# Row maxima of the first head searched in the token stage of a transformer block

## The chip, the cores and the metric

The kernel runs on one core of a Trainium2 chip. The metric is device time in microseconds, the median of several runs; lower is better. The engines are TensorE (PE, with its weight loads PEld), VectorE (DVE), ScalarE (ACT), GpSimd (POOL) and SyncE (SP), which issues most DMAs. Each engine executes its own instructions in order, and waits on semaphores that other engines and DMAs count up.

## The reference

One transformer block over x of 4096 tokens by 512 features, in fp32, with attention and a gated feed-forward net beside each other:

```python
xn  = layernorm(x)
# attention: 16 heads of 32 features, causal, scores over sqrt(32)
Q, K, V = split(xn @ W_attn.T)        # 8 of each head's 32 features of Q and K are
                                      # swapped and weighted by w_rec / w_std
att = softmax(mask(Q @ K.T / sqrt(32))) @ V @ W_proj.T
# feed-forward: weights rounded to fp8, one scale per column
ffn = ((silu(xn @ gate * gs) * (xn @ up * us)) @ down) * ds      # 512 -> 1536 -> 512
out = x + att + ffn
```

## The kernel before

fp32 products are made from 16-bit parts: a high part, a low part, and three products of them, or two where the weights are exact.

**Token stage** (`token_phase`, L50 to L613). Eight tiles of 512 tokens. For each, PE makes eight blocks of 128 features of q and k (L249), four blocks of v (L254), then 12 steps of gate and up (L268; step i makes 128 of the 1536 features, 8 products of 512 columns for gate and 8 for up), then four blocks of down (L291), between which it transposes the next tile's normalised rows (L227). ACT and DVE take q and k out in two parts (L346, L464), SP stores them to a DRAM scratch (L176) and v beside them (L181). In a gate/up step ACT computes silu (L362), DVE multiplies with up (L505), ACT makes the high part (L366) and DVE the low part (L511). Gate and up have two PSUM banks each; the other four serve transposes (`turn`) and accumulators (`acc`), which are idle in gate/up. PE waits in step i for what step i-2 left. Tile 0 and tile 7 are written out, tiles 1 to 6 are a hardware loop on each engine (L172, L305, L401, L610). While tile 0 runs, ACT and DVE also convert the feed-forward weights through a staging buffer `stage`, which is then free.

**Attention stage** (`attention_phase`, L749 on). It starts when the token stage has ended on all engines. Softmax needs a bound on each query's scores before the exponential. So a search goes ahead of each head: 34 batches, each of four products that fill four PSUM banks (128 queries x 512 keys each), and one reduction over them by DVE (`pe_search` L831, `dve_search` L878; most batches are "rows", L850 and L883, on operands of 32 rows in four row groups, from copies of k and q in `k_rep` and `q_rep`). A last reduction (L899), a transpose on PE (L903) and a negation (L910) give the shift, which a DMA (L916) writes as row 97 of q. A head has 72 slots (pairs of key blocks by a tile of 512 queries): in each, PE makes the scores of the next slot (`score_step` L1021, in two banks), ACT the exponentials (L1226), POOL the low part of the probabilities (L985), PE the product with V of three slots ago (`product_step` L1042). The search of the next head is spread over these slots: batches 0 and 1 of head h+2 stand in slots 68 and 69 of head h, batches 2 and 3 in slots 0 and 2 of head h+1, and so on to slot 63 (`batch_slots` L686). In the loop only one set of four banks serves it, so PE's next batch waits for DVE's reduction.

The loop runs seven times over two heads; heads 14 and 15 are written out behind it, and the output projection is woven into head 15 with the weights `w_proj`.

**Opening of the attention stage.** The whole search of head 0 goes ahead of everything, over two sets of banks in turn (`search_set` L827). Ahead of it DVE, POOL and ACT split the projection weights (L1131 to L1146, L972, L1245), which ACT loads (L1242) into the buffer of the probabilities. POOL fills constants, the rows of ones in `k_sb` first (L964), and PE waits for all eight of these memsets (L1012). SP issues, in order: ten loads of copies for head 0, ten for head 1, then for each of both heads three early loads of q, three of k, six late loads, one of V, and then it waits for the shift. PE makes four batches of head 1 in all before it enters the loop at slot 3:

```python
            for c in range(NBATCH):
                pe_search(pe, first, c)
            pe_turn(pe, first)
            for k in range(BEGIN_SLOT, NPAIR):
                for c in batches_at(k):
                    pe_search(pe, search_base(0, 1), c)
```

## Time and profile before

| | |
|---|---|
| median of 3 runs | 2915.86 us (2914.91 to 2916.21) |
| profiled execution, span | 2921.34 us, span 2919.5 us |
| mean granted clock of TensorE | 0.961 |
| busy in the span: PE, DVE, ACT, POOL | 2577.7, 1673.2, 1562.3, 1393.8 us |
| first instruction of the attention stage | 834.45 us |
| PE's first score, and its slot 3 | 929.20, 935.21 us |

All later rows come from the one profiled execution; times of rows count from its span's start. Busy shares are means over stages with different limits, so the rows below are taken by stage. L with a number is the line in the kernel before.

### The profile page before, as it was taken

To read this page: it belongs to the slowest core of one execution; us is meant where nothing else is said; L and a number is where in the kernel's file an instruction comes from. 1 tells how busy PE (TensorE), PEld (TensorE's weight loads), DVE (VectorE), ACT (ScalarE), POOL (GpSimd) and SP (SyncE) were. 2 spreads that over 40 slices of the span, in tenths; PEclk is the share of its full clock that TensorE was granted. 3 is DMA by queue.
4 is the path that set the end of the run, shared out by engine and by line. 5 is a ranking of instruction groups with operands and counts; after the bars stand their busy time and mean duration, and the time that the engine had idled before them with its cause. 6 is when DMAs were issued, how large, how long until landed. Compare 5 with 4: busy or idle time off the path is not lost.

```text
span 2919.5 us, 56945 instructions
## 1 busy us (share of the span) xinstructions
PE 2577.7 (88%) x19865; PEld 1125.8 (39%) x19888; DVE 1673.2 (57%) x1320; ACT 1562.3 (54%) x2830; POOL 1393.8 (48%) x846
## 2 busy tenths in 40 slices
PE   4899999999945999999999899899899899996685
PEld 1344444444412344344344344344343443442232
DVE  6633333333258766766666667667667567662543
ACT  4422222222201776777777677677677677764332
POOL 1000000000011776777768677678678677775443
PEclk9999999999976999999999999999999999998888
DMA  7211011101132122121221221221211212203433
GB/s 274 76 58 58 13 44 57 57 15 42 58 85 42 47 68 52 42 77 35 59 73 32 63 65 43 63 53 48 67 48 53 69 35 59 63 18 109 145 126 116
DMA packets 167461, 190.33 MB, mean 65 GB/s; under 512 B 94540, under 2 KB 112460, under 8 KB 167196
## 3 DMA queue, kind: packets, MB, share of 16 engines
q1 hardware_dynamic: 162284, 173.97, 19.9%
q10 hardware_dynamic: 4912, 12.87, 1.4%
q8 instruction: 161, 2.64, 0.4%
q14 instruction: 104, 0.85, 0.1%
HBM read 110.91 MB, written 75.76 MB: 64 GB/s over the span
## 4 chain that ended last, share of the span: by engine, by line
PE 44%; DVE 12%; issue 8%; POOL 3%; ACT 3%; DMA 1%; ACTq 0%; SPq 0%; POOLq 0%
PE scores_out L1033 14%; DVE row_max L883 10%; PE scores_out L1074 10%; PE scores_out L1062 9%; PE search L850 5%; ACT probs L1226 3%; POOL probs_low L985 2%; PE search L868 2%; PE search L873 1%; PE search L1121 1%; POOL parts L1006 1%; DVE row_max L887 1%; PE scores_out L1038 1%; DVE row_max L893 1%; PE scores_out L1056 1%
## 5 line engine op out<-in xcount | busy, mean ns | idle before, releaser
L1226 ACT ACTIVATE probs<-scores_out 128x512 f32<-128x512 f32 (+3 forms) x2304 | 1242.1, 561 | 605.7 <-PE scores_out L1033 355.8
L985 POOL TENSOR_TENSOR probs_low<-probs 128x1024 f16<-128x1024 f32 (+2 forms) x768 | 1296.3, 1703 | 544.7 <-ACT probs L1226 521.4
L883 DVE TENSOR_REDUCE row_max<-search 128x4 f32<-128x2048 f32 x434 | 995.2, 2293 | 352.7 <-PE search L850 352.7
L1033 PE MATMUL scores_out<-q_sb,k_sb 97*64 97x512 f16 (+3 forms) x4608 | 849.5, 375 | 92.8 <-ACT probs L1226 64.6
L1033 PEld LDWEIGHTS scores_out<-q_sb,k_sb 97*64 97x64 f16 x4608 | 271.1, 108 | 614.3 <-ACT probs L1226 399.1
L1074 PE MATMUL scores_out<-probs,v_parts 128*64 128x512 bf16 (+3 forms) x3072 | 452.1, 364 | 0.0
L1062 PE MATMUL scores_out<-probs,v_sb 128*64 128x512 f32 (+1 forms) x1536 | 416.7, 596 | 0.0
L964 POOL MEMSET k_sb<- 1x4096 f16 x2 | 7.0, 3506 | 739.4 <-POOLq L51 739.3
L268 PE MATMUL tok_ps<-xt_part,gate_up 128*128 128x512 f16 x1536 | 333.9, 379 | 4.6 <-DVE fuse L505 2.8
L1074 PE MATMUL scores_out<-probs_low,v_parts 128*64 128x512 f16 (+3 forms) x1536 | 302.1, 354 | 0.0
L850 PE MATMUL search<-attn_part,parts 32*128 32x512 f16 x1736 | 175.4, 394 | 88.8 <-DVE row_max L883 63.8
L268 PEld LDWEIGHTS tok_ps<-xt_part,gate_up 128*128 128x128 bf16 x1536 | 149.7, 98 | 187.5 <-DVE fuse L505 5.6
L505 DVE SCALAR_TENSOR_TENSOR fuse<-tok_ps,up_scale,gate 128x512 f32<-128x512 f32 x96 | 72.1, 751 | 253.3 <-PE tok_ps L268 243.5
L1074 PEld LDWEIGHTS scores_out<-probs,v_parts 128*64 128x64 f16 x3072 | 170.9, 111 | 76.3 <-issue 3.2
L291 PE MATMUL tok_ps<-down,fuse_part 128*128 128x512 bf16 x745 | 168.0, 379 | 14.3 <-DVE fuse_part L511 13.5
L249 PE MATMUL tok_ps<-xt_part,w_qk_sb 128*128 128x512 f16 x768 | 169.6, 381 | 8.8 <-DVE qk_part L464 7.3
L362 ACT ACTIVATE gate<-tok_ps,gu_scale_sb 128x512 f32<-128x512 f32 x96 | 65.8, 686 | 186.7 <-PE tok_ps L268 186.7
L1121 PE MATMUL search<-w_proj_sb,attn_part 128*128 128x512 f16 x384 | 102.4, 425 | 53.3 <-DVE attn_part L1177 44.4
L850 PEld LDWEIGHTS search<-attn_part,parts 32*128 32x128 f16 x1736 | 43.9, 91 | 252.7 <-DVE row_max L883 192.3
L346 ACT ACTIVATE qk_part<-tok_ps,feat 128x512 f16<-128x512 f32 x64 | 44.0, 688 | 154.9 <-PE tok_ps L249 146.1
L1074 PEld LDWEIGHTS scores_out<-probs_low,v_parts 128*64 128x64 f16 x1536 | 97.2, 108 | 74.9 <-POOL probs_low L985 7.5
L1038 PE MATMUL scores_out<-mask_kq,ident 128*64 128x128 bf16 x1024 | 123.5, 224 | 0.0
(141 smaller groups left out, 1844.3 us busy)
## 6 DMA issues: line engine op xcount, KB each, us to landing
out_scratch<-out_sb SPq DMA_DIRECT2D x120, 256.0 KB
qk_scratch<-qk_part SPq DMA_DIRECT2D x128, 128.0 KB, 2.0
v_scratch<-v_rows SPq DMA_DIRECT2D x32, 512.0 KB, 2.6
attn_part<-qk_scratch SPq DMA_DIRECT2D x32, 512.0 KB
v_sb<-v_scratch SPq DMA_DIRECT2D x16, 1024.0 KB, 10.7
parts<-out_scratch SPq DMA_DIRECT2D x32, 512.0 KB
k_sb<-qk_scratch SPq DMA_DIRECT2D x96, 128.0 KB, 2.5
q_sb<-qk_scratch SPq DMA_DIRECT2D x48, 224.0 KB, 3.7
```

The costliest lines, as they stand in the source:

```text
L249: mm = nc.tensor.matmul(acc[n % 2][:, :], w_qk[:, n // CC, wp, c, f * P:(f + 1) * P], xt_part[:, xp, c, :], **edge)
L268: mm = nc.tensor.matmul(gu[k][i % 2][:, :], gate_up[:, k, c, i * P:(i + 1) * P], xt_part[:, part, c, :], start=(c == 0 and part == 0), sto ...
L291: mm = nc.tensor.matmul(acc[n % 2][:, :], fuse_part[:, part, i, b * P:(b + 1) * P], down[:, i, :], start=(i == 0 and part == 0), stop=(i = ...
L850: mm = nc.tensor.matmul(banks[:, x, :], q_rep[b][tile, g * P:(g + 1) * P], k_rep[b][tile, j * QT:(j + 1) * QT], start=True, stop=True)
L883: ins = nc.vector.reduce_max(row_max[:, g * TB:(g + 1) * TB, j], banks[:, :, :], AX.X)
L985: nc.gpsimd.tensor_tensor(probs_low[:, buf, 0:width], probs[:, n % NP_BUF, 0:width], probs_high[:, n % NP_BUF, 0:width, 1], ALU.subtract)\
L1033: mm = nc.tensor.matmul(bank[h:h + 2 * D, 0:width], k_sb[s][0:ROWS + 1, j * P + h:j * P + h + 2 * D], q_sb[s][0:ROWS + 1, i * QT + q0:(i + ...
L1038: mm = nc.tensor.matmul(bank[h:h + 2 * D, 0:P], keep["ident16"][:, h:h + 2 * D], keep["mask_kq"][:, :], start=False, stop=True)
L1062: mm = nc.tensor.matmul(bank[HALVES[x]:HALVES[x] + 2 * D, q0:QT], v_sb[s][:, j, :], probs[:, n % NP_BUF, col:col + width], start=first_pai ...
L1074: mm = nc.tensor.matmul(bank[HALVES[x]:HALVES[x] + 2 * D, q0:QT], v_parts[s][:, j, at:at + 2 * D], rhs, start=first_pair and part == 0 and ...
L1121: mm = nc.tensor.matmul(search[m % 2][:, :], attn_part[:, i % 2, ap, c, b * P:(b + 1) * P], w_proj[:, wp, c, :], start=(c == 0 and p == 0) ...
L1226: nc.scalar.activation(probs[:, n % NP_BUF, col:col + width], scores[m % BANKS][:, 0:width], ACT.Exp, scale=EXP_SCALE).then_inc(exp_done, 1)
```

## The change

The search of head 0 moves into gate/up of token tiles 1 to 7. When tile t's q and k are stored, SP loads k of head 0 (four copies) and four blocks of 128 queries back, into the staging buffer; PE makes a batch behind a gate/up step, into the four banks of `turn` and `acc`, and DVE reduces it behind its work of that step. Tile 1 has 3 batches (those of tile 0 among them), tile t then t+1, 36 in all, 8 of them on the diagonal (products of 128 to 512 columns, four mask products and four reductions); they stand behind steps 2 to 10. For this the token loop is unrolled on SP, PE and DVE. PE waits for the reductions before the down products.

In the attention stage the search of head 0 and its loads fall away, PE waits for seven memsets, turns the maxima, makes the scores of slots 0 to 3, waits for the late loads of head 0, and then makes the four batches of head 1 in one row. SP's order is: early loads of head 0, the shift, V of head 0, copies for head 1, late loads of head 0, the loads of head 1, and last `w_proj`. The projection weights are split in head 14: DVE's reduction behind slot 3, POOL's all-reduce behind slot 4, DVE's factors behind slot 9, ACT's copy behind slot 11, DVE's split behind slot 13.

```diff
+def first_batches(t):
+
+    if t == 0:
+        return []
+    return ([(0, 0)] if t == 1 else []) + [(t, j) for j in range(t + 1)]
...
+        staged = stage[:, :, :].rearrange("p k i -> p (k i)").bitcast(F16)
+        k_rep = staged[:, 0:T]
+        q_rep = [staged[:, T + b * P:T + (b + 1) * P] for b in (0, 1)]
+        row_max = keep["row_max"]
...
-        ps = [ctx.enter_context(nc.psum_tensor(f"tok_ps{n}", [P, QT], F32)) for n in range(8)]
+        search_ps = ctx.enter_context(nc.psum_tensor("turn_acc", [P, TILES, QT], F32))
+        ps = [search_ps[:, n, :] for n in range(TILES)]
         turn = ps[0:2]
         acc = ps[2:4]
...
-        gu = [ps[4:6], ps[6:8]]
+        gu = [[ctx.enter_context(nc.psum_tensor(f"gate_up_ps{k}{n}", [P, QT], F32)) for n in (0, 1)] for k in (0, 1)]
...
+        searches = [first_batches(t) for t in range(NT)]
+        searched = lambda t: sum(len(s) for s in searches[:t])
+        search_step = lambda t, m: 2 + m * (IT - 2) // len(searches[t])
+        searches_at = lambda t, i: [m for m in range(len(searches[t])) if search_step(t, m) == i]
...
-            with sp.Fori(0, NT) as t:
+            for t in range(NT):
...
+                sp.wait_ge(qk_saved[0], ((t + 1) * (NQK // 2) + 1) * 32)
+                if t == 0:
+                    sp.wait_ge(slab_cast, NPRE)
+                    sp.wait_ge(slab_peak, 2 * CC)
+                if t >= 2:
+                    sp.wait_ge(search_ready, searched(t))
+                sp.dma_start(k_rep[:, t * QT:(t + 1) * QT], scratch["qk"][1, 0, 0:D, t * QT:(t + 1) * QT]
+                             .unsqueeze(0).broadcast_to([TILES, D, QT])).then_inc(rep_in[t % 2], 16)
+                for x in range(TILES):
+                    r = t * TB + x
+                    sp.dma_start(q_rep[t % 2][x * D:(x + 1) * D, :],
+                                 scratch["qk"][0, 0, 0:D, r * P:(r + 1) * P]).then_inc(rep_in[t % 2], 16)
...
+            nc.gpsimd.memset(row_max[:, :, :], MASKED).then_inc(const_done, 1)
...
+            def search(t, m):
+                r, j = searches[t][m]
+                done = searched(t) + m
+                if m == 0:
+                    pe.wait_ge(v_ready, t * TB + TB)
+                if j == r:
+                    pe.wait_ge(rep_in[r % 2], (r // 2 + 1) * COPIES)
+                elif j == 0:
+                    pe.wait_ge(rep_in[t % 2], (t // 2 + 1) * COPIES)
+                if done > 0:
+                    pe.wait_ge(search_used, done)
+                for x in range(TILES):
+                    rows, width = slice(x * D, (x + 1) * D), (x + 1) * P if j == r else QT
+                    mm = nc.tensor.matmul(search_ps[:, x, 0:width], q_rep[r % 2][rows, :],
+                                          k_rep[rows, j * QT:j * QT + width], start=True, stop=j < r)
+                for x in range(TILES) if j == r else ():
+                    mm = nc.tensor.matmul(search_ps[:, x, x * P:(x + 1) * P], keep["ident16"][:, :],
+                                          keep["mask_qk"][:, :], start=False, stop=True)
+                mm.then_inc(search_ready, 1)
...
+                    for m in searches_at(t, i):
+                        search(t, m)
+                if not first:
+                    pe.wait_ge(search_used, searched(t + 1))
...
-            with pe.Fori(1, NT - 1) as t:
+            for t in range(1, NT - 1):
...
+            def search_max(t, m):
+                r, j = searches[t][m]
+                if searched(t) + m == 0:
+                    dve.wait_ge(const_done, 6)
+                dve.wait_ge(search_ready, searched(t) + m + 1)
+                if j < r:
+                    ins = nc.vector.reduce_max(row_max[:, r * TB:(r + 1) * TB, j], search_ps[:, :, :], AX.X)
+                else:
+                    for x in range(TILES):
+                        ins = nc.vector.reduce_max(row_max[:, r * TB + x, DIAG:DIAG + 1],
+                                                   search_ps[:, x, 0:(x + 1) * P], AX.X)
+                ins.then_inc(search_used, 1)
...
+                    for m in searches_at(t, i):
+                        search_max(t, m)
...
+PEAK_SLOT, FACTOR_SLOT, W_HIGH_SLOT, W_SPLIT_SLOT = 3, 9, 11, 13
...
-        w_raw = probs[:, :, :].rearrange("p b q -> p (b q)")[:, 0:CC * C]
...
+        w_raw = parts[:, 0, :, :].rearrange("p k q -> p (k q)")
...
-            dve.wait_ge(search_used, base["chunk"] + NBATCH)
+            if base is not first:
+                dve.wait_ge(search_used, base["chunk"] + NBATCH)
...
-            nc.gpsimd.memset(row_max[:, :, :], MASKED).then_inc(filled, 1)
...
-            pool.wait_ge(peak_ready, 1)
-            nc.gpsimd.partition_all_reduce(w_peak[:, 1:2], w_peak[:, 0:1], P,
-                                           bass.bass_isa.ReduceOp.max).then_inc(peak_all, 1)
...
+                if n == PEAK_SLOT + 1:
+                    pool.wait_ge(peak_ready, 1)
+                    nc.gpsimd.partition_all_reduce(w_peak[:, 1:2], w_peak[:, 0:1], P,
+                                                   bass.bass_isa.ReduceOp.max).then_inc(peak_all, 1)
...
-            pe.wait_ge(filled, 8)
-            for c in range(NBATCH):
-                pe_search(pe, first, c)
+            pe.wait_ge(filled, 7)
             pe_turn(pe, first)
-            for k in range(BEGIN_SLOT, NPAIR):
-                for c in batches_at(k):
-                    pe_search(pe, search_base(0, 1), c)
...
+            pe.wait_ge(early_loaded[0], LOADS)
             for x in (0, 1):
                 score_step(0, 0, x)
             for n in range(PV_LAG):
-                slot(0, n)
+                slot(0, n, searching=False)
+            pe.wait_ge(late_loaded[0], LOADS)
+            for k in (*range(BEGIN_SLOT, NPAIR), *range(PV_LAG)):
+                for c in batches_at(k):
+                    pe_search(pe, search_base(0, 1), c)
...
-            dve.wait_ge(w_in, 16)
...
-            dve.wait_ge(filled, 3)
-            for c in range(NBATCH):
-                dve_search(dve, first, c)
             dve_max(dve, first)
...
+                if n == PEAK_SLOT:
+                    dve.wait_ge(w_in, 16)
+                    nc.vector.tensor_reduce(w_peak[:, 0:1], w_raw, AX.X, ALU.max, apply_absolute_value=True)\
+                        .then_inc(peak_ready, 1)
+                if n == FACTOR_SLOT:
+                    dve.wait_ge(peak_all, 1)
+                    nc.vector.tensor_scalar(w_factor[:, 1:2], w_peak[:, 1:2], 1e-30, 1.0 / W_TOP,
+                                            ALU.max, ALU.mult).then_inc(w_step, 1)
+                    dve.wait_ge(w_step, 1)
+                    nc.vector.reciprocal(w_factor[:, 0:1], w_factor[:, 1:2]).then_inc(w_step, 1)
+                    nc.vector.tensor_tensor(w_factor[:, 2:3], w_factor[:, 1:2], keep["v_scale"][:, :], ALU.mult)\
+                        .then_inc(w_step, 1)
+                if n == W_SPLIT_SLOT:
+                    dve.wait_ge(w_high, 1)
+                    nc.vector.scalar_tensor_tensor(out=w_proj[:, 1, :, :].rearrange("p c f -> p (c f)"),
+                                                   in0=w_raw, scalar=w_factor[:, 0:1],
+                                                   in1=w_proj[:, 0, :, :].rearrange("p c f -> p (c f)"),
+                                                   op0=ALU.mult, op1=ALU.subtract).then_inc(w_split, 1)
...
-            act.dma_start(w_raw.rearrange("p (c f) -> p c f", c=CC),
-                          a["w_proj"].rearrange("(c p) f -> p c f", p=P)).then_inc(w_in, 16)
-            act.wait_ge(w_step, 2)
-            nc.scalar.activation(w_proj[:, 0, :, :].rearrange("p c f -> p (c f)"), w_raw, ACT.Copy,
-                                 scale=w_factor[:, 0:1]).then_inc(w_high, 1)
-            act.wait_ge(w_split, 1)
...
-            convert_v(0, 16)
             LAG = PV_LAG + OUT_LAG
             for n in range(LAG):
                 for x in (0, 1):
                     exp_step(0, n, x)
+                if n == 0:
+                    convert_v(0, 16)
...
+                if n == W_HIGH_SLOT:
+                    act.wait_ge(w_step, 2)
+                    nc.scalar.activation(w_proj[:, 0, :, :].rearrange("p c f -> p (c f)"), w_raw, ACT.Copy,
+                                         scale=w_factor[:, 0:1]).then_inc(w_high, 1)
...
-                sp_load_copies(sp, b, b)
-            for b in (0, 1):
                 sp_load(sp, b, b, 0, slice(0, EARLY_Q), early_loaded)
                 sp_load(sp, b, b, 1, slice(0, EARLY_K), early_loaded)
+                if b == 0:
+                    sp_shift(sp, first)
+                    sp_load_v(sp, b, b)
+                    sp_load_copies(sp, 1, 1)
                 sp_load_late(sp, b, b)
-                sp_load_v(sp, b, b)
-            sp_shift(sp, first)
+            sp_load_v(sp, 1, 1)
+            sp.dma_start(w_raw.rearrange("p (c f) -> p c f", c=CC),
+                         a["w_proj"].rearrange("(c p) f -> p c f", p=P)).then_inc(w_in, 16)
...
+                        sp.wait_ge(w_split, 1)
```

## Rows read from the trace of the kernel before

**Rows 1.** Windows: length, busy (count) of PE, PEld, DVE, ACT, POOL; clock, DMA share, GB/s.

```profile
760.00:834.00 74.00, 70.92 (x328) 31.90 (x327) 21.66 (x33) 16.99 (x28) 0.00 (x0) 1.00 0.08 32
834.00:935.00 101.00, 32.49 (x297) 11.87 (x297) 85.98 (x51) 7.76 (x11) 15.16 (x12) 0.55 0.41 89
935.00:1036.00 101.00, 96.39 (x899) 41.46 (x897) 70.07 (x39) 73.87 (x138) 74.77 (x45) 0.98 0.15 44
```

**Rows 2.** Chain of waits in order of time, 820 to 960 us: start, length, what.

```profile
834.45 3.52 POOL k_sb L964
...
844.67 0.89 POOL v_parts L970
...
846.32 2.01 ACT w_proj_sb L1245
...
866.16 48.36 DVE row_max L883 x22
```

**Rows 3.** Timeline of PE, 925 to 936 us: start, busy, instruction, idle before.

```profile
925.62 0.61 PE L850 MATMUL search<-attn_part,parts 32*128 32x512 f16 x4 [0.46 <-DVE shift L910]
928.63 0.61 PE L850 MATMUL search<-attn_part,parts 32*128 32x512 f16 x4 [2.40 <-DVE row_max L883]
929.20 0.64 PE L1033 MATMUL scores_out<-q_sb,k_sb 97*64 97x512 f16 x2
...
935.21 0.64 PE L1033 MATMUL scores_out<-q_sb,k_sb 97*64 97x512 f16 x2
```

**Rows 4.** Timeline of DVE, 848 to 926 us.

```profile
848.35 2.35 DVE L1141 SCALAR_TENSOR_TENSOR w_proj_sb<-probs,w_factor,w_proj_sb 128x2048 f16<-128x2048 f32 x1 [2.01 <-ACT w_proj_sb L1245]
...
917.04 0.69 DVE L891 TENSOR_REDUCE row_max<-search 128x4 f32<-128x512 f32 x1 [0.27 <-PE search L873]
917.65 1.22 DVE L893 TENSOR_REDUCE row_max<-search 128x4 f32<-128x1024 f32 x1
...
925.20 0.28 DVE L910 TENSOR_SCALAR shift<-search 32x128 f16<-32x128 f32 x1 [0.38 <-PE search L903]
```

**Rows 5.** Timeline of SP's DMA issues, 844 to 926 us; the length is the issue's.

```profile
844.14 0.55 SPq L933 DMA_DIRECT2D attn_part<-qk_scratch  x1
...
856.07 1.36 SPq L922 DMA_DIRECT2D q_sb<-qk_scratch  x3
...
863.23 0.42 SPq L942 DMA_DIRECT2D v_sb<-v_scratch  x1
863.69 13.16 SPq L922 DMA_DIRECT2D q_sb<-qk_scratch  x3
...
925.50 0.64 SPq L916 DMA_DIRECT2D q_sb<-shift  x1
```

**Rows 6.** DMA to landing: k_sb (median, last number), then tiles q_sb, v_sb.

```profile
k_sb<-qk_scratch SPq DMA_DIRECT2D x12, 128.0 KB, 5.4
...
DMA to landing us min/median/max: 3.7/4.3/15.5
...
DMA to landing us min/median/max: 8.1/11.9/15.6
```

**Rows 7.** Chain of waits in the loop, around 1304 us.

```profile
1303.98 0.33 PE search L850 x4
1304.31 0.36 PE scores_out L1033 x2
```

**Rows 8.** The page's groups: mask product of the scores.

```profile
L1038 PE MATMUL scores_out<-mask_kq,ident 128*64 128x128 bf16 x1024 | 123.5, 224 | 0.0
```

**Rows 9.** Timeline of DVE in a gate/up step of token tile 5.

```profile
682.66 0.75 DVE L505 SCALAR_TENSOR_TENSOR fuse<-tok_ps,up_scale,gate 128x512 f32<-128x512 f32 x1 [2.10 <-PE tok_ps L268]
683.33 0.68 DVE L511 TENSOR_TENSOR fuse_part<-fuse,fuse_part 128x512 f16<-128x512 f32 x1
```

**Rows 10.** Timeline of DVE in head 14, about slots 4 and 15.

```profile
2522.86 2.29 DVE L883 TENSOR_REDUCE row_max<-search 128x4 f32<-128x2048 f32 x1 [1.04 <-PE search L850]
...
2540.17 2.29 DVE L883 TENSOR_REDUCE row_max<-search 128x4 f32<-128x2048 f32 x1 [1.93 <-PE search L850]
```

More of the change, by code:

```diff
@@ L299, in tile @@
                             transposes(t + 1, c)
-            pe.wait_ge(const_done, 5)
+            pe.wait_ge(const_done, 6)
             for c in range(CC):
@@ L609, in _ @@
             tile(0, first=True)
-            with dve.Fori(1, NT - 1) as t:
+            for t in range(1, NT - 1):
                 tile(t)
@@ L824, in attention_phase @@
         block = ctx.enter_context(nc.Block())
-        def search_set(base, c):
-            return other_ps if base is first and c % 2 else search_ps
         def pe_search(pe, base, c):
@@ L833, in pe_search @@
             b = base["buffer"]
-            banks = search_set(base, c)
+            banks = search_ps
             if c == 0:
                 pe.wait_ge(rep_early[b], base["copies"])
-                if base is not first:
-                    pe.wait_ge(shift_ready, base["head"])
+                pe.wait_ge(shift_ready, base["head"])
             if c == LATE_BATCH:
@@ L843, in pe_search @@
                 pe.wait_ge(late_loaded[b], base["loads"])
-            used = c - 1 if base is first else c
-            if used > 0:
-                pe.wait_ge(search_used, base["chunk"] + used)
+            if c > 0:
+                pe.wait_ge(search_used, base["chunk"] + c)
             if kind == "rows":
@@ L879, in dve_search @@
             kind, g, j = BATCHES[c]
-            banks = search_set(base, c)
+            banks = search_ps
             dve.wait_ge(search_ready, base["chunk"] + (c + 1))
@@ L950, in search_base @@
                     "head": it * 2 + ahead,
-                    "chunk": it * (2 * NBATCH) + ahead * NBATCH,
-                    "copies": it * COPIES + (ahead // 2 + 1) * COPIES,
+                    "chunk": it * (2 * NBATCH) + (ahead - 1) * NBATCH,
+                    "copies": it * COPIES + (ahead + 1) // 2 * COPIES,
                     "loads": it * LOADS + (ahead // 2 + 1) * LOADS,
@@ L1078, in product_step, with slot @@
                 mm.then_inc(pv_done, 1)
-            def slot(it, n, last=False):
+            def slot(it, n, last=False, searching=True):
                 head, k = divmod(n, NPAIR)
                 ahead = searched_in(head, k)
-                base = search_base(it, ahead) if not last or ahead == 1 else None
+                base = search_base(it, ahead) if searching and (not last or ahead == 1) else None
                 scored = n + 1 < NIT or not last
@@ L1424, in build @@
             "v_scale": sb(ctx, "v_scale", [P, 1], F32),
+            "row_max": sb(ctx, "row_max", [P, NB, MAXIMA], F32),
         }
```

23 lines of the change are left out of this document (6 added, 17 removed).

## The prediction

> **What bounds the kernel now.** I began with three windows beside each other, each about as long as a token tile or a head [rows 1]: in the last token tile PE is busy 70.92 of 74 us, in the first head of the loop 96.39 of 101 us, and between them, from 834 to 935, only 32.49 of 101 us, at a granted clock of 0.55. In that stretch DVE is busy 85.98 us. So PE sets the time on both sides and DVE in the middle. The chain of waits says why [rows 2]: after the memsets and the split of the projection weights come 22 reductions of 48.36 us in one piece, 2.20 us each, with no gap; the reductions ahead of these and behind are of the same search. Then I read the PE timeline of the middle [rows 3]: the first score of head 0 starts at 929.20, and PE reaches slot 3, its loop, at 935.21. I count from S = 834.45, the first instruction of the attention stage [rows 2]: loop entry is S+100.8. The change is worth what it takes off that number, less what it adds to PE elsewhere.
>
> **Part 1, the new way to the loop.** The search of head 0 (34 batches) leaves this stretch, and so does the projection split. What is late next? Three things are followed on their own queue.
>
> POOL: its last memset still ends at 844.67+0.89 = 845.56 [rows 2]; the memset of the row maxima moves out, some 0.3 us, so S+10.8. PE waits for it before it turns the maxima. From the end of the reduction over the maxima to the end of the shift took 0.7 us, by the shift's row, which has 0.38 us of waiting and 0.28 us of work [rows 4]. The shift is ready at S+11.5. Its DMA was issued at 925.50 and the scores began at 929.20, 3.7 us later [rows 3, 5], so the first score comes at S+15.2 instead of S+94.8.
>
> SP: while it waits for the shift it issues only the six early loads, which land long before. Then stand in its queue the shift (0.64 us), V of head 0 (0.42), ten copies for head 1 (844.14 to 856.07 now, 11.93) and six late loads of head 0 (twice 1.36) [rows 5], which end at S+11.5+0.64+0.42+11.93+2.7 = S+27.2 if nothing stops the queue. But V does: the three loads issued behind it took 13.16 us and not 1.36, so 11.8 us were lost [rows 5]. That V took 15.6 us to land and the other one 8.1 [rows 6]; the new one starts in an emptier queue, so I take a stop shorter by those 7.5 us, 4.3 us (an estimate). Issue of the late loads ends at S+31.5, and with the 5.4 us to landing [rows 6] they are there at S+36.9. PE is made to wait for them before the search of head 1. The scores, exponentials and the V conversion of slots 0 to 2 fit in ahead of that.
>
> PE then has the four batches of head 1 that precede slot 3 in one row, with one PSUM set, each waiting for DVE to free it: 928.63-925.62 = 3.01 us from one to the next and 0.61 for the last [rows 3], 9.6 us in all. Loop entry: S+46.5, with DVE still at the fourth batch, as before. Gain 100.8-46.5 = **54.3 us**. Bounds: no stop at V and a landing of 3.7 give S+40.5 (6 us better); the full stop of 11.8 and the worst landing, 15.5 (q_sb) [rows 6], give S+64.1 (18 us worse). I take the middle reading because V was slow only with other loads ahead of it. The clock is low on entry in both kernels: cost 0, within 2 us either way, since PE was as sparse before [rows 1].
>
> **Part 2, the search in the token stage.** It adds 36 batches, 28 of them full and 8 on the diagonal, to the gate and up steps 2 to 10 of tiles 1 to 7, where PE is the bound. PE executes them in order, so their whole PE time is added. In the loop, at full clock, a full batch takes 1304.31-1303.98 = 0.33 us [rows 7]: 28 x 0.33 = 9.2. A diagonal batch has four mask products more; the nearest, with weights of half the width, has a record of 224 ns that overlaps its neighbours' [rows 8]. Between 0.05 and 0.22 each I take 0.10, the middle of the overlapping pairs: 8 x (0.33+0.40) = 5.8. Together **15.0 us**; from below 28 x 0.21 + 8 x 0.4 = 9 (the columns alone), from above, with the 0.61 of the half-clock record [rows 3], 28 x 0.61 + 8 x 1.5 = 29.
>
> The Trainium skill speaks against this ("TensorEngine Tiling (Array Packing)", Key Properties): changing the tiling mode drains TensorE. Here every batch of 32-row tiles stands between products of full height, so there are 72 changes. With the 175 ns that the skill gives for a drain ("TensorE: Matmul & The Clock Gate", Single matmul latency) the estimate is 12.6 us more. The row of 0.33 us [rows 7] stands between products of another tile shape too, so it holds both of its changes and leaves them 0.12 us: the trace bears out a third of it at most, and that third is in my sum.
>
> DVE is what hides the rest. A step of gate and up takes 3.45 us (2.10 idle, 0.67 to the next issue, 0.68) [rows 9]. A batch adds 2.20 us of DVE (48.36/22) [rows 2], and 0.33 to PE: DVE needs 0.67+0.68+2.20 = 3.55 of a step of 3.78. It fits with 0.2 us to spare in each of the steps that have a batch; tile 7 has 8 in a row of 9. A diagonal batch of four reductions, 128 to 512 wide, costs about 1280/2048 of that and four starts: between 0.61 (917.65-917.04, for 512 elements) [rows 4] x 2.5 = 1.5 and 2.2, no more than a full one. The maxima of a tile are done by step 10, before the down product needs the banks. The q and k copies of a tile are issued behind the last V store and have nearly three gate/up steps, some 9 us, to land; the loads of this kind that had a quiet queue took 3.7 to 5.4 [rows 6]. Cost 0; if they took the 15.5 of the worst row [rows 6] it would be 6 us for each of six tiles.
>
> The unrolled loop removes nothing: the DVE rows show a steady 3.45 us a step inside it, and the last tile, which is already written out, has the same PE share [rows 1, 9]. I cost it at 0, within 3 us either way. The memset moved to the head of the token stage runs on POOL before anything needs it: 0.
>
> **Part 3, the projection weights in head 14.** Their load is last in SP's opening queue and has some 1600 us. Moved into the loop are on DVE a reduction as wide as a search reduction (2.29 [rows 10]), three steps of single columns and the split (2.35 [rows 4]), on ACT the 2.01 us copy [rows 2], on POOL one all-reduce, which POOL's idle hides. DVE's idle before the batch behind slot 3 is 1.04 us and before the one behind slot 13 it is 1.93 [rows 10], so 1.25 and 0.4 remain; ACT's copy holds the exponentials that PE waits for, up to 2.01, I take 1.3; the small steps hide in what idle is left. SP waits for the split before the early sums' loads, and behind it queues one output store that PE does not need for two tiles. **3.0 us**, from 0 to the whole 2.29+2.35+2.01 = 6.7.
>
> **Sum.** -54.3 + 15.0 + 3.0 = **-36.3 us**. The profiled execution took 2921.34 us around its span of 2919.5; it becomes 2885.0, the span 2883. The median of the runs, 2915.86, lies 5.5 us below that execution, so I predict 2880 us. Its own range is 2868 to 2894, from the PE and queue bounds that can go together.
>
> **Rivals.**
> A. The late loads hold the entry longer: full stop behind V and slow landing, S+64. For it: the 13.16 us row. Against it: the queue is emptier. Gain 36.7, net -18.7: 2897. Chance 0.12.
> B. The PE price is the upper one (each batch, or each change of shape, costs its full record): 29 us rather than 15, net -22: 2894. The drain rule by itself gives 2892, the same case. Chance 0.12.
> C. The other side: DVE becomes the bound of the token stage. Place: the wait of PE for the previous batch's maxima, in order ahead of the next gate product. It decides once DVE needs more than PE's 3.78 us a step; at 3.55 the margin is 0.23. If the reductions were not overlapped at all, each batch would add its 2.2 us: 28 x 2.2 + 8 x 1.7 = 75 us, and -54.3+75+3 = +24: 2940. For it: the margin is thin, and PE and DVE share the set of banks. Against it: past the margin only the excess is paid, not the whole. Chance 0.06.
> D. The change doesn't do what it says: the entry is still late because something else of the opening (early loads, POOL's memsets) takes the place, and the gain equals what PE pays: 2916, no change. Against it: each of these ended before S+40 [rows 2, 5]. Chance 0.05.
> E. No stop at V and the projection work fully hidden: 54.3+6, minus 12: net -48, 2868. Chance 0.10.
>
> **Numbers.** Forecast 0.55. Faster by over 0.2% (5.8 us, about what a measurement of this kernel tells from none): forecast, A, B, E = 0.89; within: D, 0.05; slower: C, 0.06. The range holding 8 in 10 runs from E's far side to A's: 2862 to 2902.
>
> **What would show it.** The token tiles 1 to 7 longer by 1 to 3 us each, tile 7 by most, with PE still above 95% and no PE wait for the maxima; the first score some 15 us after the attention stage's start; PE idle until the late loads land, then four searches 3 us apart, and a loop entry 47 us in; head 14 longer by 3 us and the other heads unchanged. It is wrong if PE waits for DVE between gate/up steps, or if the wait for the late loads ends after S+50.

## The result and the profile after

The change makes the kernel faster, by less than half of what was forecast. Median before 2916.03 us (2914.91 to 2921.08, four runs), after 2899.28 us (2896.72 to 2901.76, four runs): ratio 0.9939, 95% interval 0.9922 to 0.9956, a gain of 16.8 us where 36.3 were forecast. The profiled execution after took 2896.72 us, span 2894.8, mean granted clock 0.966. The two spans differ by 24.7 us and not by 16.8, because the profiled execution before lay 5.3 us above its median and the one after 2.6 us below. The account below is made between the two traces.

| stretch | before | after | difference | forecast |
|---|---|---|---|---|
| span's start to the attention stage's first instruction | 834.45 | 851.40 | +16.95 | +15.0 |
| from there to the shift of head 1 | 200.97 | 150.95 | -50.0 | -54.3 |
| shift of head 1 to shift of head 14 | 1471.99 | 1468.24 | -3.75 | 0 |
| head 14: shift of head 14 to shift of head 15 | 116.06 | 132.78 | +16.7 | +3.0 |
| last shift to the end | 296.0 | 291.4 | -4.6 | 0 |
| sum | | | -24.7 | -36.3 |

The shifts are DVE's 16 records of L980 (L910 before). One line of the table is far off: head 14.

The windows of the kernel after: a stretch of the last token tile, the opening, head 14; columns as in [rows 1].

```profile
760.00:834.00 74.00, 72.47 (x356) 31.38 (x355) 37.38 (x41) 20.41 (x33) 0.00 (x0) 1.00 0.15 53
851.00:902.00 51.00, 6.77 (x41) 1.96 (x41) 7.74 (x6) 5.93 (x10) 15.49 (x10) 0.54 0.70 138
2470.00:2603.00 133.00, 109.62 (x999) 48.26 (x995) 87.02 (x49) 83.28 (x154) 85.16 (x51) 0.92 0.14 34
```

Beside [rows 1], the opening has shrunk from 101 to 51 us: DVE's 85.98 us have become 7.74, and the DMA share has risen from 0.41 to 0.70. The transfers are what is late next, as PE's rows below show. In the token stage PE still has 98% and DVE has risen from 21.66 to 37.38 of 74 us: the reductions went under the products. Head 14 holds 133.0-109.6 = 23 us of PE idle, with the clock at 0.92.

PE in the opening, timeline after (start, busy, instruction, idle before):

```profile
862.30 0.39 PE L973 MATMUL search<-ident,head_max 128*32 128x128 f32 x1 [12.62 <-POOL v_parts L1039]
865.11 0.64 PE L1096 MATMUL scores_out<-q_sb,k_sb 97*64 97x512 f16 x2 [2.42 <-DMA q_sb<-shift]
...
892.59 0.61 PE L919 MATMUL search<-attn_part,parts 32*128 32x512 f16 x4 [17.37 <-DMA k_sb<-qk_scratch]
...
901.63 0.61 PE L919 MATMUL search<-attn_part,parts 32*128 32x512 f16 x4 [2.40 <-DVE row_max L952]
902.18 0.64 PE L1096 MATMUL scores_out<-q_sb,k_sb 97*64 97x512 f16 x2
```

With S' = 851.40, the first score comes at S'+13.7, then PE waits 17.37 us for the late loads of head 0, makes four searches 3.01 us apart as in [rows 3], and enters slot 3 at S'+50.8. SP's issues in that stretch:

```profile
863.71 0.58 SPq L1012 DMA_DIRECT2D v_sb<-v_scratch  x1
864.33 3.38 SPq L1003 DMA_DIRECT2D attn_part<-qk_scratch  x1
...
876.27 1.59 SPq L992 DMA_DIRECT2D k_sb<-qk_scratch  x3
```

The stop behind V is in the 3.38 us of the next issue, where one such issue took 0.55 [rows 5]. The late loads' issue ended at 877.86, S'+26.5. The chain of waits (start, length, what) has the load that PE waits for land at 892.55, S'+41.1:

```profile
877.25 15.29 DMA k_sb<-qk_scratch
```

The token stage, PE and then DVE in tile 7:

```profile
811.42 0.40 PE L279 MATMUL turn_acc<-stage 32*128 32x512 f16 x4
811.75 3.63 PE L323 MATMUL gate_up_ps<-xt_part,gate_up 128*128 128x512 f16 x16
815.31 0.40 PE L279 MATMUL turn_acc<-stage 32*128 32x512 f16 x4
815.64 3.63 PE L323 MATMUL gate_up_ps<-xt_part,gate_up 128*128 128x512 f16 x16
```

```profile
812.79 2.29 DVE L520 TENSOR_REDUCE row_max<-turn_acc 128x4 f32<-128x2048 f32 x1
815.41 0.75 DVE L577 SCALAR_TENSOR_TENSOR fuse<-gate_up_ps,up_scale,gate 128x512 f32<-128x512 f32 x1 [0.33 <-PE gate_up_ps L323]
```

A step with a batch takes 815.64-811.75 = 3.89 us, 0.44 more than the 3.45 of [rows 9]. DVE has 0.33 us of idle left in it.

Head 14, PE's longest wait in the kernel after (engine, line waited for: us in total, times, longest):

```profile
PE scores_out L1137 <- POOL probs_low L1050: 11.0, 1, 11.0
```

POOL's timeline there says what stands between the low parts that PE waits for:

```profile
2485.39 1.68 POOL L1050 TENSOR_TENSOR probs_low<-probs 128x896 f16<-128x896 f32 x1 [1.69 <-ACT probs L1294]
2494.43 0.38 POOL L1068 PARTITION_ALL_REDUCE w_peak<-w_peak  x1 [7.35 <-issue]
2501.62 4.52 POOL L1050 TENSOR_TENSOR probs_low<-probs 128x384 f16<-128x384 f32 x3 [6.82 <-issue]
```

The all-reduce of 0.38 us has 7.35 us of nothing ahead of it and 6.82 us behind it, 14.5 us in which POOL makes no low part. "issue" means that no semaphore explains it. The view of line L1068 names what stands there, on POOL's sequencer (count, duration in ns, first and last start):

```profile
L1068 POOLq MODIFY_POOL_CONFIG  x2: 11/11/11, 2487.3 to 2487.3; - x2
```

The pair stands 7.1 us ahead of the all-reduce, and a second pair at 2494.8, 6.8 us ahead of the next low part. Each lasts under 0.1 us by its record; the time is behind it.

### The profile page after: what moved, and what is told of

It reads as the page before. It is cut to its first block, busy times and chain, and to the rows that moved or that the text cites. A ratio compares the mean times of both kernels' runs of the same rounds, so it can differ in the third digit from the quotient of the medians.

```text
span 2894.8 us, 56015 instructions
## 1 busy us (share of the span) xinstructions
PE 2574.8 (89%) x19808; PEld 1121.4 (39%) x19808; DVE 1672.0 (58%) x1340; ACT 1563.0 (54%) x2830; POOL 1395.6 (48%) x846
## 4 chain that ended last, share of the span: by engine, by line
PE 44%; DVE 10%; issue 7%; ACT 3%; POOL 3%; DMA 1%; SPq 1%; ACTq 0%; POOLq 0%
PE scores_out L1096 14%; PE scores_out L1137 10%; PE scores_out L1125 9%; DVE row_max L952 8%; PE search L919 5%; ACT probs L1294 3%; POOL probs_low L1050 2%; PE search L937 2%; PE search L1189 1%; PE search L942 1%; POOL parts L1075 1%; PE scores_out L1101 1%; DVE row_max L956 1%; DVE row_max L962 1%; PE search L926 1%
## 5 line engine op out<-in xcount | busy, mean ns | idle before, releaser
L952 DVE TENSOR_REDUCE row_max<-search 128x4 f32<-128x2048 f32 x420 | 963.1, 2293 | 377.6 <-PE search L919 377.6
L323 PE MATMUL gate_up_ps<-xt_part,gate_up 128*128 128x512 f16 x1536 | 342.3, 381 | 4.3 <-ACT gate L421 3.7
L919 PE MATMUL search<-attn_part,parts 32*128 32x512 f16 x1680 | 167.4, 388 | 71.9 <-DVE row_max L952 46.4
L323 PEld LDWEIGHTS gate_up_ps<-xt_part,gate_up 128*128 128x128 bf16 x1536 | 147.9, 98 | 186.3 <-issue 10.2
L577 DVE SCALAR_TENSOR_TENSOR fuse<-gate_up_ps,up_scale,gate 128x512 f32<-128x512 f32 x96 | 72.1, 751 | 195.0 <-PE gate_up_ps L323 186.0
L350 PE MATMUL turn_acc<-down,fuse_part 128*128 128x512 bf16 x768 | 170.5, 379 | 12.3 <-DVE fuse_part L583 12.3
L421 ACT ACTIVATE gate<-gate_up_ps,gu_scale_sb 128x512 f32<-128x512 f32 x96 | 65.9, 687 | 213.7 <-PE gate_up_ps L323 213.7
L304 PE MATMUL turn_acc<-xt_part,w_qk_sb 128*128 128x512 f16 x768 | 169.4, 381 | 8.6 <-DVE qk_part L536 7.1
L405 ACT ACTIVATE qk_part<-turn_acc,feat 128x512 f16<-128x512 f32 x64 | 44.0, 688 | 154.8 <-PE turn_acc L304 144.5
```

The source lines that it names most:

```text
L304: mm = nc.tensor.matmul(acc[n % 2][:, :], w_qk[:, n // CC, wp, c, f * P:(f + 1) * P], xt_part[:, xp, c, :], **edge)
L323: mm = nc.tensor.matmul(gu[k][i % 2][:, :], gate_up[:, k, c, i * P:(i + 1) * P], xt_part[:, part, c, :], start=(c == 0 and part == 0), sto ...
L350: mm = nc.tensor.matmul(acc[n % 2][:, :], fuse_part[:, part, i, b * P:(b + 1) * P], down[:, i, :], start=(i == 0 and part == 0), stop=(i = ...
L919: mm = nc.tensor.matmul(banks[:, x, :], q_rep[b][tile, g * P:(g + 1) * P], k_rep[b][tile, j * QT:(j + 1) * QT], start=True, stop=True)
L952: ins = nc.vector.reduce_max(row_max[:, g * TB:(g + 1) * TB, j], banks[:, :, :], AX.X)
```

## The experiments

Two theories of the miss in head 14. P: POOL reconfigures itself for the all-reduce and back, and each way costs about 7 us, whatever the operation. Rival R (W in the text of e1): head 14 is longer because of DVE's and ACT's added work on the projection weights. For the opening, L: the late loads hold the entry because they stand behind V and the copies; its rivals are named with each run. Times of runs are medians; before took 2916.3 us beside e1 to e4 and 2917.6 us beside e5 to e8.

### e1_plain_copy: no reconfiguration in head 14

```diff
-                    nc.gpsimd.partition_all_reduce(w_peak[:, 1:2], w_peak[:, 0:1], P,
-                                                   bass.bass_isa.ReduceOp.max).then_inc(peak_all, 1)
+                    nc.gpsimd.tensor_copy(w_peak[:, 1:2], w_peak[:, 0:1]).then_inc(peak_all, 1)
```

> The changed kernel with POOL's all-reduce over partitions in head 14 replaced by a plain copy of the same column on POOL (so the projection factor is each partition's own; left out: the maximum across partitions). All DVE and ACT work of the projection split stays in head 14. Theory P (POOL loses about 7 us ahead of the all-reduce and 7 us behind it, for which PE waits at the low part): the time from the shift before head 14 to the shift before head 15 falls from 132.8 to 118 to 120 us, the kernel loses 13 to 15 us, to about 2885. Rival W (the reduction, the copy and the split hold DVE and ACT): that stretch stays above 128 us and the kernel above 2894.

Measured: 2887.6 us, ratio to before 0.9896 [0.988, 0.9913]; head 14 took 120.10 us. POOL and PE in it:

```profile
2486.85 1.68 POOL L1050 TENSOR_TENSOR probs_low<-probs 128x896 f16<-128x896 f32 x1 [1.69 <-ACT probs L1293]
2488.72 0.19 POOL L1068 COPY w_peak<-w_peak 128x1 f32<-128x1 f32 x1 [0.19 <-DVE w_peak L1237]
2488.87 0.83 POOL L1050 TENSOR_TENSOR probs_low<-probs 128x384 f16<-128x384 f32 x1
```

```profile
2501.03 0.41 PE L1095 MATMUL scores_out<-q_sb,k_sb 97*64 97x512 f16 x2 [2.29 <-ACT probs L1293]
```

Both gaps are gone, and 132.78-120.10 = 12.7 us of the 16.7 with them: P holds, at the upper end of its 118 to 120 us; the kernel is 2.6 us above its 2885. R has the other 4.0 us. What the two parts are made of, the windows from shift to shift say, for before, after and e1:

```profile
2507.41:2623.47 116.06, 105.47 (x997) 46.09 (x998) 82.39 (x44) 81.48 (x154) 83.02 (x49) 0.99 0.15 39
2470.59:2603.37 132.78, 109.40 (x997) 48.26 (x998) 87.02 (x49) 83.28 (x155) 84.86 (x50) 0.92 0.14 34
2472.05:2592.15 120.10, 107.31 (x997) 46.95 (x999) 87.01 (x49) 83.31 (x155) 84.72 (x50) 0.96 0.15 37
```

PE makes the same 997 products in all three. From e1 to after they take 2.1 us longer and PE idles 10.6 us more, nearly the whole of its wait of 10.97: that is the 12.7. From before to e1 they take 1.8 us longer and PE idles 2.2 us more, and the waits say for whom, first before and then e1:

```profile
PE search L850 <- DVE row_max L883: 7.2, 5, 4.8
PE scores_out L1033 <- ACT probs L1226: 1.1, 4, 0.5
```

```profile
PE search L919 <- DVE row_max L952: 7.1, 5, 4.8
PE scores_out L1095 <- ACT probs L1293: 3.4, 5, 2.3
```

PE waits 2.3 us more for ACT, which makes its copy, and no more for DVE than before.

### e6_two_reduces: operation or reconfiguration

```diff
+                    pool.wait_ge(peak_all, 1)
+                    nc.gpsimd.partition_all_reduce(w_peak[:, 1:2], w_peak[:, 0:1], P,
+                                                   bass.bass_isa.ReduceOp.max).then_inc(filled, 1)
```

> The changed kernel with a second all-reduce directly behind the first in head 14. Theory P (the price is the change of POOL's configuration ahead and behind, the all-reduce itself takes 0.4 us): head 14 stays at 133 to 134 us. Rival (each all-reduce costs its 14 us): head 14 at 146 or more.

Measured, one run: 2898.51 us, head 14 133.3 us. POOL:

```profile
2493.80 0.38 POOL L1068 PARTITION_ALL_REDUCE w_peak<-w_peak  x1 [7.25 <-issue]
2494.28 0.35 POOL L1071 PARTITION_ALL_REDUCE w_peak<-w_peak  x1
2501.69 4.52 POOL L1050 TENSOR_TENSOR probs_low<-probs 128x384 f16<-128x384 f32 x3 [7.07 <-issue]
```

The second all-reduce follows in 0.1 us and takes 0.35. The price is of the change between the two kinds of instruction, and is paid once for both; head 14 is within the 133 to 134 us that P expected.

### e2_opening: the split of the weights back to the opening

ACT loads the weights ahead of its exponentials; DVE's reduction, POOL's all-reduce, DVE's factors and split and ACT's copy stand in the opening, and the places in head 14 go.

```diff
+            pool.wait_ge(peak_ready, 1)
+            nc.gpsimd.partition_all_reduce(w_peak[:, 1:2], w_peak[:, 0:1], P,
+                                           bass.bass_isa.ReduceOp.max).then_inc(peak_all, 1)
...
-                if n == PEAK_SLOT + 1:
-                    pool.wait_ge(peak_ready, 1)
...
             dve_max(dve, first)
+            dve.wait_ge(w_in, 16)
+            nc.vector.tensor_reduce(w_peak[:, 0:1], w_raw, AX.X, ALU.max, apply_absolute_value=True)\
+                .then_inc(peak_ready, 1)
             dve_shift(dve, first)
...
+            act.dma_start(w_raw.rearrange("p (c f) -> p c f", c=CC),
+                          a["w_proj"].rearrange("(c p) f -> p c f", p=P)).then_inc(w_in, 16)
```

> The changed kernel with the whole projection split back in the opening of the attention stage: load on ACT's queue, reduction ahead of the shift, all-reduce behind POOL's memsets, copy behind the conversion of V, split ahead of DVE's first search. Theory P, with the 17 us for which PE waits for the late loads as cover: head 14 takes 116 us as its neighbours, the loop entry stays 50.8 us behind the start of the stage, the kernel loses 16 to 18 us, to about 2882. Rival: the load and POOL's change of configuration (some 7 us each way) delay V's low part or the loads and move the loop entry by 5 us or more; then it gains under 12 us.

Measured: 2885.09 us, ratio 0.9888 [0.9871, 0.9904], 14.2 us below after; head 14 took 116.99 us, and slot 3 came 50.0 us into the stage. POOL in the opening:

```profile
861.75 0.95 POOL L1039 MEMSET v_parts<- 128x1024 f16 x1
864.01 0.37 POOL L1041 PARTITION_ALL_REDUCE w_peak<-w_peak  x1 [1.31 <-DVE w_peak L1200]
873.25 2.12 POOL L1046 TENSOR_TENSOR v_parts<-v_sb,v_parts 128x1024 f16<-128x1024 f32 x1 [8.87 <-ACT v_parts L1309]
```

Here the all-reduce starts 1.31 us behind the memsets, released by DVE, with no change ahead of it: the token stage has an all-reduce too, and the memsets between don't undo its configuration. Casts don't either: in the kernel before, the token stage's second all-reduce (L215, 86.31) follows a cast (L211, 84.86, 1.47 us) at once, and its line has no MODIFY_POOL_CONFIG; in e1 the copy L1068 stands between two low parts with no gap. So the two kinds between which the change is paid here are the all-reduce and `tensor_tensor`. The way back lies in the 8.87 us in which POOL waits for ACT anyway. Head 14 is back within 1 us of before (116.06), and the entry, which waits for transfers, isn't later. The same operation costs 12.7 us in head 14 and nothing that shows here. As this run moves DVE's and ACT's work too, it doesn't part P from R; e1 does. The gain of 14.2 us is short of the 16 to 18 expected: in the trace head 14 gave 15.8, but the loop over heads took 2.4 us more than in after (1470.7 for 1468.2).

### e3_late_first: late loads ahead of V and the copies

```diff
                 sp_load(sp, b, b, 1, slice(0, EARLY_K), early_loaded)
+                sp_load_late(sp, b, b)
                 if b == 0:
                     sp_shift(sp, first)
                     sp_load_v(sp, b, b)
                     sp_load_copies(sp, 1, 1)
-                sp_load_late(sp, b, b)
```

> The changed kernel with the six late loads of head 0 issued ahead of the shift, in the 7 us in which SP waits for it. Theory L (the loop entry hangs on the last landing of the late loads, which stand behind V and ten copies): the wait then ends on the first five copies for head 1, 26 to 30 us behind the stage's start instead of 41, the entry comes 11 to 15 us earlier, the kernel takes 2885 to 2888. Rival: the shift's small DMA lands later behind the loads, or the copies take the place and land as late; entry within 4 us of 50.8.

Measured: 2887.06 us, ratio 0.9894 [0.9876, 0.9912]; head 14 unchanged at 132.84. PE in the opening:

```profile
882.36 0.61 PE L919 MATMUL search<-attn_part,parts 32*128 32x512 f16 x4 [5.42 <-issue]
...
891.94 0.64 PE L1096 MATMUL scores_out<-q_sb,k_sb 97*64 97x512 f16 x2
```

The attention stage starts at 852.85 here, so slot 3 is at +39.1 instead of +50.8: 11.7 us, and the median fell by 12.2. L holds: the same loads, issued before V and the copies, no longer hold PE. Its row does not name what the first search now waits for ("issue"); it starts at +29.5, in the 26 to 30 us at which the first five copies were expected.

### e7_both: e2 and e3 together

> The projection split in the opening and the late loads ahead of the shift together. If the two gains lie apart (one in head 14, one ahead of the loop) they add: 14 + 12 us off the changed kernel's 2899, 2873. If the projection's load and split lie in the wait that the late loads made and come out once it is gone: the entry is later than 40 us behind the start of the stage and the sum falls short by what is over.

Measured: 2872.15 us, ratio 0.985 [0.9833, 0.9866]. Slot 3 at +37.4, head 14 at 116.06 us. The two gains add: against after 14.2 and 12.2 would give 2872.9. This kernel is 45 us faster than before, where after is 17.

### e8_early_turn: is the start or the transfers the bound of the entry

To e7, PE's turn of the maxima ahead of its wait for the memsets, and the reduction over the weights behind the shift:

```diff
-            pe.wait_ge(filled, 7)
             pe_turn(pe, first)
+            pe.wait_ge(filled, 7)
...
             dve_max(dve, first)
+            dve_shift(dve, first)
             dve.wait_ge(w_in, 16)
...
-            dve_shift(dve, first)
```

> As the one before, and PE turns the maxima before it waits for POOL's seven memsets (DVE's reduction of the projection weights goes behind the shift). The memsets end 11 us behind the start of the stage and the shift waited for them, and SP's V and copies for the shift. Expected: the shift is ready some 2 us behind the start instead of 11.5, V and the copies are issued 8 to 9 us earlier, the first score waits for the memsets alone (12 us), the loop entry comes 6 to 9 us earlier than in the kernel before this, 2864 to 2867. If the DMA work and not its start sets the entry: under 3 us.

Measured: 2869.24 us, ratio 0.9839 [0.9823, 0.9855], 2.9 us below e7 with ranges that overlap (2868.41 to 2872.63, and 2869.18 to 2873.95). SP and PE:

```profile
858.23 0.58 SPq L1012 DMA_DIRECT2D v_sb<-v_scratch  x1
858.85 7.43 SPq L1003 DMA_DIRECT2D attn_part<-qk_scratch  x1
866.33 3.40 SPq L1007 DMA_DIRECT2D parts<-qk_scratch  x4
```

```profile
879.22 0.61 PE L919 MATMUL search<-attn_part,parts 32*128 32x512 f16 x4 [4.57 <-issue]
...
888.80 0.64 PE L1096 MATMUL scores_out<-q_sb,k_sb 97*64 97x512 f16 x2
```

V is issued at 858.23 instead of 863.8, but the next issue takes 7.43 us, 4.18 in e7, so of the 5.6 us 2.3 are left at the copies behind it (866.33, in e7 868.67), and nothing of them at PE: the first search starts at 879.22, as in e7 (879.30), where 6 to 9 us earlier was expected. The windows of e7 (851 to 889) and of e8 show the transfers at 0.85 and 0.94 of the DMA engines' time:

```profile
851.00:889.00 38.00, 7.06 (x43) 2.11 (x45) 12.82 (x11) 7.82 (x11) 17.59 (x11) 0.54 0.85 182
```

```profile
851.00:889.00 38.00, 7.04 (x43) 2.18 (x45) 14.19 (x12) 7.82 (x11) 17.89 (x11) 0.52 0.94 189
```

So the rival won: an earlier start queues the transfers earlier and lands them no earlier. That in e7 and e8 their amount sets the entry fits the 0.94; no run took transfers away, so it is not shown.

### e4_twice: columns or changes of shape

The four products of each full batch are issued twice, into the same banks:

```diff
-                for x in range(TILES):
+                for x in [*range(TILES)] * (1 if j == r else 2):
```

> The changed kernel with the four products of each of the 28 full batches in the token stage issued twice (same operands, same result). A step with a batch takes 3.88 us against 3.45 without. Theory D (0.21 us of the 0.43 are columns, the rest is lost at the two changes of tile shape): the second four cost 0.21 to 0.24 each batch, the step takes 4.10, the token stage grows by 6 to 7 us. Rival (every batch costs 0.43 with its own weight loads): the step takes 4.3, the stage grows by 12. If DVE's margin of 0.3 us were the bound, nothing would grow.

Measured, one run: 2904.23 us, span 2902.3. PE:

```profile
822.18 0.61 PE L279 MATMUL turn_acc<-stage 32*128 32x512 f16 x8
822.73 3.63 PE L323 MATMUL gate_up_ps<-xt_part,gate_up 128*128 128x512 f16 x16
826.28 0.61 PE L279 MATMUL turn_acc<-stage 32*128 32x512 f16 x8
```

A step is now 826.28-822.18 = 4.10 us against 3.89: four more products cost 0.21, where the theory had 0.21 to 0.24 and the rival 0.43. The stage ended at 858.70, 7.3 us later than in after. The first four cost 0.44, so 0.22 us of a batch are not its columns. They lie at its two ends, some 0.1 us each, where the tile shape changes; within a step, where PE waits on semaphores too, the 16 products follow each other at 0.216 (16 x 0.216 = 3.46, and a step without a batch takes 3.45). So the changes of shape are the likely cause; no run made a batch without them.

### e5_unroll_only: the unrolled loop by itself

The kernel before, with the token loops of SP, PE and DVE written out:

```diff
...
-            with pe.Fori(1, NT - 1) as t:
+            for t in range(1, NT - 1):
                 tile(t)
...
```

> The kernel before with one part of the change alone: the token loop written out on SP, PE and DVE (ACT's stays). Theory U0: no effect, a token tile takes 96.6 us as before, the attention stage starts within 1 us of 834.5, the kernel stays within 0.2% of 2916. Rival U1 (straight code is fetched late, or the loop's jumps had a cost): the tiles differ by more than 0.3 us each, 2 us in all. The three wait times of the attention loop and of the projection tail show besides how far these vary with nothing changed in them.

Measured: 2921.3 us (nine runs, 2918.06 to 2930.8) against 2917.6, ratio 1.0019 [1.0007, 1.003]. The tiles took 96.68 us (before 96.60) and the attention stage started at 834.55: in the token stage it costs nothing. The loop over heads, whose code is the same, took 1476.9 us from the shift of head 1 to that of head 14, against 1472.0. The difference lies in the first slots behind the loop's jump: between the shifts of heads 8 and 9, the 13th to the 25th exponential take 17.35 us and in before 15.60, and those behind them 89.0 us in both. The tail was 5.8 us shorter in this trace. So the 3.7 us by which the median lies above before, a difference clear of the noise, have no cause that is shown.

## Why the prediction was wrong, and what of it held

**The step that failed** is in Part 3: "on POOL one all-reduce, which POOL's idle hides". It cost 12.7 us (after against e1). Two things were wrong in it. The price: the step names none; the operation's record is 0.35 to 0.38 us, but 7.35 and 6.82 us of reconfiguration lie around it. And the cover: POOL's idle in head 14 is there, more than a quarter of the time, but in pieces (1.69 us is the one ahead, 5.59 the longest in the kernel before), and no piece hides 7 us. In the kernel before, the way back has a cover; POOL's row behind its all-reduce:

```profile
880.05 2.11 POOL L977 TENSOR_TENSOR v_parts<-v_sb,v_parts 128x1024 f16<-128x1024 f32 x1 [34.15 <-ACT v_parts L1250]
```

POOL had nothing to do for 34.15 us. What I could have seen is POOL's sequencer, which in the trace of before shows the pair directly behind the all-reduce, by the view of line L977 (columns as for L1068):

```profile
L977 POOLq MODIFY_POOL_CONFIG  x2: 85/85/85, 845.8 to 845.9; - x2
```

It is a sign that moving the operation moves a change of configuration with it. The price could not be read there, and not every such pair has it: the first one of the same trace (L195, 1.8 us) stands 0.1 us ahead of the instruction that it belongs to. The Trainium skill gives one ("GPSIMD Engine Reference", 2.1 Instruction dispatch): the first call to a freshly loaded kernel pays some 6 us more, with no instruction in the profile. The runs show more for the way in, 7.25 to 7.35, and 6.8 to 7.1 for the way back as well, of which that section does not speak.

The waiting cost more than itself. PE and ACT behind it, in the kernel after:

```profile
2502.49 0.42 PE L1137 MATMUL scores_out<-probs_low,v_parts 128*64 128x128 f16 x2 [10.97 <-POOL probs_low L1050]
...
2512.20 0.41 PE L1096 MATMUL scores_out<-q_sb,k_sb 97*64 97x512 f16 x2 [2.29 <-ACT probs L1294]
```

```profile
2509.67 2.00 ACT L1339 ACTIVATE w_proj_sb<-parts,w_factor 128x2048 f16<-128x2048 f32 x1 [1.30 <-DVE w_factor L1245]
```

The window from 2502 to 2506.5, with the columns of [rows 1], has PE at work with a granted clock of 0.50, where it had 1.00 ahead of the wait:

```profile
2480.00:2490.00 10.00, 8.68 (x80) 3.89 (x78) 8.99 (x5) 6.97 (x14) 4.34 (x3) 1.00 0.65 145
...
2502.00:2506.50 4.50, 4.01 (x22) 2.14 (x24) 0.00 (x0) 2.02 (x4) 4.14 (x3) 0.50 0.05 5
```

That is the lower of the two levels, 1.2 GHz, granted behind 10.97 us in which PE stood still. Eight products of a diagonal search take 0.98 us in the chain of waits here, where the chain of before has 0.56 in head 14. PE lost 11.0 of POOL's 14.5 us, since the slots ahead still had work, and 2.1 us more in slower products (109.40 for 107.31 in e1).

**The rest of Part 3** was 4.0 us in e1 where 3.0 were forecast, and that this is near is luck. ACT's copy makes PE wait 2.3 us more, and not the 1.3 that I took. DVE's work, costed at 1.25 and 0.4, costs nothing: PE's waits for it are 7.2 us in before and 7.1 in e1. The other 1.8 us are slower products, for which Part 3 has no term: behind the wait for ACT the granted clock in e1 was 0.64 from 2501 to 2505, after 1.00 from 2490 to 2498.

**Part 1** had the right mechanism and order: first score at +13.7 (forecast 15.2), then idle until the late loads, then four searches in 9.6 us (forecast 9.6), entry at +50.8 (forecast 46.5). The mis-sized term is the loads' landing, 41.1 for 36.9, and it is two errors of opposite sign that in part cancel: the issue ended at +26.5 and not at +31.5, as the ten copies took 9.9 us with the stop behind V in it (864.33 to 874.27), where I had 11.93 and 4.3; then the last loads landed 14.7 us after issue where I took the median of 5.4. I had noted the 15.5 of the worst row [rows 6] and set it aside, because V had been slow only with other loads ahead. The copies for head 1 stood ahead of these loads, so they were such loads themselves. The clock of the opening was as low as before, as forecast: 0.54 after and 0.55 before. Rival A's mechanism was there at a quarter of its size: +4.3 of its +17.6. That its time, 2897, is near the measured 2899 is luck.

**Part 2**, 15.0 forecast, 16.95 measured at the stage's end. The tiles grew by 14.2 (1 to 6) and 3.7 (7), 17.9 in all, and tile 0 with the start was 0.9 shorter; in the kernels with the same token stage, that stage ends between 851.2 and 852.9. A full batch costs 0.44 and not 0.33 (tiles 3 to 6, each with one more, grow by 0.43 to 0.44 each): in [rows 7] I took the time between two starts in the chain, and missed that about 0.11 us of change falls ahead of the first start (here 16 products of 0.216 behind 811.75 end at 815.2, and the batch starts at 815.31). So what I left to the two changes of shape, 0.12 us a batch, is too low; e4 has 0.22 beyond the columns. The rule of the Trainium skill that a change of the tiling mode drains TensorE ("TensorEngine Tiling (Array Packing)", Key Properties) fits this. The estimate of 0.35 a batch, from the 175 ns of the Trainium skill ("TensorE: Matmul & The Clock Gate", Single matmul latency), is too high. A diagonal batch, 0.73 forecast, took 0.67 in tile 7. DVE fits, as said, with 0.33 us over rather than 0.2, and no wait of PE for the maxima shows: rival C is out. The loads of copies back to the staging buffer cost nothing, also as forecast: no wait of PE in the token stage is for them.

**Not forecast** are -3.75 us in the loop and -4.6 in the tail. The tail lies between 290.2 and 297.4 us over ten kernels in which nothing of it differs but addresses (before 296.0, after 291.4, e2 297.4, e5 290.2), so I take it as scatter and not the change, though each has one trace. For the loop see below. Without these two the trace would have gained 16.4 us.

**From trace to median**: I carried before's distance of 5.5 us between profiled execution and median over to the kernel after. There the profiled execution lay 2.6 us below the median. One execution per kernel does not fix that distance; it is 7.6 us (2.6 and the 5.0 I had taken off) of the 19.3 between forecast and median.

## What to carry to other kernels

Before an operation is moved to another place on its engine, look at the engine's sequencer records beside it in the old place: what it needs around it moves along, and a long idle there can hide its price. On POOL an all-reduce between two `tensor_tensor` cost 14 us of the engine for 0.4 us of work, so put it where POOL idles anyway, or several in a row. Where a wait in front of many transfers is removed, the transfers can be the next bound, as here: order them by who waits for them first, and take the landing time from rows with the same traffic ahead, not from the median.

## What was unexpected of the hardware

- POOL's change to the all-reduce takes 7.25 to 7.35 us and the change back 6.8 to 7.1, with nothing on the engine; the configuring instruction's own record is 11 to 85 ns. Two all-reduces in a row pay once; memsets or casts between two do not force a change.
- A batch of four 32-row products between products of full height costs 0.22 us beyond its columns, most likely for its two changes of shape.
- The loop over heads took 1472.0 us before, 1467.7 to 1471.1 in after and the seven kernels made from it, and 1476.9 in e5, with the same code. The difference sits in the first slots behind the loop's jump. It goes with the place of the projection split, which is outside the loop: the five kernels with the split in head 14 (after, e1, e3, e4, e6) took 1467.7 to 1468.2, the three made from after with it in the opening (e2, e7, e8) 1470.7 to 1471.1. So some 3 of the -3.75 us go with that part of the change. Where the code lies is a guess at the cause; no run varied that alone, and it stays open.
